# An expert stage that multiplies its second argument in PSUM and feeds the first router weight into its input

### What is the reference?

```python
def _L0_ffn_ref(x, Wg, W1, b1, W2, b2):
    K = 2
    logits = jnp.einsum('btd,de->bte', x, Wg)
    probs = jax.nn.softmax(logits, axis=-1)
    top_p, _top_i = jax.lax.top_k(probs, K)
    top_p = top_p / jnp.sum(top_p, axis=-1, keepdims=True)
    b2_sum = jnp.sum(b2, axis=0)
    out = jnp.zeros_like(x)
    for i in range(K):
        w_in = x * top_p[..., i:i + 1]
        h = jax.nn.gelu(jnp.einsum('btd,edf->ebtf', w_in, W1) + b1[:, None, None, :], approximate=False)
        out = out + jnp.einsum('ebtf,efd->btd', h, W2) + b2_sum
    return out
```

### What does the change do?

- One token group of the expert stage has 448 tokens; there are 7 groups (224 chunks in place of 256).
- VectorE multiplies the normed input by the first router weight once per attention group (`feed`), and the up product is made of that. The second weight is kept as the ratio of second to first.
- In the expert stage VectorE multiplies 448 columns by the ratio, from one PSUM bank to its neighbour. Gelu reads both banks. There are three such pairs of banks; an up product waits until the gelu of the pair's last user has ended.
- Every fourth add of the two halves runs on VectorE, the others on GpSimd.
- In the attention stage ScalarE no longer copies the input and one of the two spread weights; VectorE no longer forms the second weight, and has `feed` in its place.

```diff
@@ attention stage, VectorE and ScalarE @@
+            def feed(dve, g, first_weights):
+                dve.wait_ge(spread_done, 2 * g + 1)
+                here = normed[:, bass.ds(g * T, T)]
+                nc.vector.tensor_tensor(here, ffn_input(g), first_weights, ALU.mult).then_inc(fed_done, 1)
-                def keep_input(g):
-                    act.wait_ge(ffn_x_done, g + 1)
-                    nc.scalar.activation(normed[:, bass.ds(g * T, T)], ffn_x[:, :], ACT.Copy).then_inc(ffn_in_done, 1)
-
-                def keep_scales(g, i):
-                    act.wait_ge(spread_done, 2 * g + i + 1)
-                    nc.scalar.activation(scales[:, bass.ds(g, 1), i * T:i * T + T], psum[:, spread_bank(g, i), 0:T].unsqueeze(1), ACT.Copy).then_inc(scales_done, 1)
+                def keep_ratio(g):
+                    act.wait_ge(spread_done, 2 * g + 2)
+                    nc.scalar.activation(ratios[:, bass.ds(g * T, T)], psum[:, spread_bank(g, 1), 0:T], ACT.Copy).then_inc(ratio_kept, 1)
@@ expert stage @@
-            DEPTH = 4
+            FG = 7
+            FT = TOKENS // FG
+            DEPTH = 3
+            OUTS = 4
+            def before_pair(c):
+                return c - DEPTH if c >= DEPTH else (-2, -1, -3)[c]
+
+            def pair(c):
+                return 2 * (c % DEPTH)
@@ TensorE, up @@
-                    if not (isinstance(g, int) and n < DEPTH):
-                        pe.wait_ge(scaled_done, n - DEPTH + 1)
-                    xs = bass.ds(g * T, T)
-                    to = psum[:, c % DEPTH, 0:T]
+                    if not (first(g) and c < DEPTH):
+                        pe.wait_ge(gelu_done, FC * g + before_pair(c) + 1)
+                    xs = bass.ds(g * FT, FT)
+                    to = psum[:, pair(c), 0:FT]
@@ VectorE @@
                 def scale(g, c):
-                    n = FC * g + c
-                    if c == 0 and isinstance(g, int) and g == LAST:
-                        dve.wait_ge(scales_done, 2 * GROUPS)
-                    dve.wait_ge(up_done, n + 1)
-                    if not (isinstance(g, int) and n < DEPTH):
-                        dve.wait_ge(gelu_done, n - DEPTH + 1)
-                    nc.vector.tensor_tensor(scaled[:, c % DEPTH, :].rearrange("p (i t) -> p i t", i=2),
-                                            psum[:, c % DEPTH, 0:T].unsqueeze(1).broadcast_to([128, 2, T]),
-                                            scales[:, bass.ds(g, 1), :].rearrange("p a (i t) -> p (a i) t", i=2),
+                    dve.wait_ge(up_done, FC * g + c + 1)
+                    at = pair(c)
+                    nc.vector.tensor_tensor(psum[:, at + 1, 0:FT], psum[:, at, 0:FT], ratios[:, bass.ds(g * FT, FT)],
                                             ALU.mult).then_inc(scaled_done, 1)
+
+                def add(g, c):
+                    dve.wait_ge(gelu_done, FC * g + c + 1)
+                    if not (first(g) and c < HIDDEN):
+                        dve.wait_ge(down_done, FC * g + c - HIDDEN + 1)
+                    nc.vector.tensor_tensor(hidden[:, c % HIDDEN, :], act_out[:, c % OUTS, 0, :], act_out[:, c % OUTS, 1, :],
+                                            ALU.add).then_inc(quad_added, 1)
@@ ScalarE @@
                 def gelu(g, c):
-                    n = FC * g + c
-                    act.wait_ge(scaled_done, n + 1)
-                    if not (isinstance(g, int) and n < DEPTH):
-                        act.wait_ge(hidden_done, n - DEPTH + 1)
-                    nc.scalar.activation(act_out[:, c % DEPTH, :], scaled[:, c % DEPTH, :], ACT.Gelu,
+                    act.wait_ge(scaled_done, FC * g + c + 1)
+                    if not (first(g) and c < OUTS):
+                        if closes(c):
+                            act.wait_ge(quad_added, quads(g, c))
+                        else:
+                            act.wait_ge(pool_added, pool_adds(g, c) - (QUAD - 1) + 1)
+                    at = pair(c)
+                    nc.scalar.activation(act_out[:, c % OUTS, :, :], psum[:, at:at + 2, 0:FT], ACT.Gelu,
                                          bias=vec[:, V_B1 + c:V_B1 + c + 1]).then_inc(gelu_done, 1)
```

More of the change, by code:

```diff
@@ L695, in router @@
                     for t in range(4):
-                        mm = pe.matmul(psum[0:QT, X1, 8 * t:8 * t + 8], ffn_x[:, t * QT:t * QT + QT], wg_sb[:, :], start=True, stop=True)
+                        mm = pe.matmul(psum[0:QT, X1, 8 * t:8 * t + 8], ffn_input(g)[:, t * QT:t * QT + QT], wg_sb[:, :], start=True, stop=True)
                     mm.then_inc(router_done, 1)
@@ L924, in norm_ffn @@
                     dve.wait_ge(rstd3_done, g + 1)
-                    if not (known(g) and g == 0):
-                        dve.wait_ge(ffn_in_done, g)
-                    nc.vector.tensor_tensor(ffn_x[:, :], psum[:, X1, 0:T], rstd3[:, :], ALU.mult).then_inc(ffn_x_done, 1)
+                    nc.vector.tensor_tensor(ffn_input(g), psum[:, X1, 0:T], rstd3[:, :], ALU.mult).then_inc(ffn_x_done, 1)
                 def router_top(g):
@@ L1050, in vit_tower @@
             w2_sb = sb("w2_sb", [128, FC, D], F32, own)
[L1051 to L1058, removed]
+            act_out = sb("act_out", [128, OUTS, 2, FT], F32, own)
+            hidden = sb("hidden", [128, HIDDEN, FT], F32, own)
+            hidden_hi = sb("hidden_hi", [128, 2, FT], F32R, own)
+            hidden_lo = sb("hidden_lo", [128, 2, FT], F32R, own)
+            w2_hi = sb("w2_hi", [128, FC // QUAD, D], F32R, own)
+            w2_lo = sb("w2_lo", [128, FC // QUAD, D], F32R, own)
+            result = sb("result", [128, FT], F32, own)
             last_diag = sb("last_diag", [QT, 8, QT], F32, own)
-            W2_PARTS = 8
             w2_in = [sem(f"w2_in{i}") for i in range(W2_PARTS)]
@@ L1077, in vit_tower, with first, closes, quads @@
             SUM = (6, 7)
[L1078 to L1089, removed]
+            SPREAD, SPREAD_AT = 7, 24
+            ADD_LAG, HIGH_LAG, LOW_LAG = 2, 3, 4
+            def first(g):
+                return isinstance(g, int) and g == 0
+            def closes(c):
+                return c % QUAD == QUAD - 1
+            def quads(g, c):
+                return FC // QUAD * g + c // QUAD
+            def pool_adds(g, c):
+                return (FC - FC // QUAD) * g + (QUAD - 1) * (c // QUAD) + c % QUAD
+            def before_pair(c):
+                return c - DEPTH if c >= DEPTH else (-2, -1, -3)[c]
+            def pair(c):
+                return 2 * (c % DEPTH)
             block = own.enter_context(nc.Block())
@@ L1110, in down @@
                         pe.wait_ge(result_done, g - 1)
[L1111 to L1117, removed]
+                    if c == 0 and isinstance(g, int) and g == 1:
+                        pe.wait_ge(ratio_kept, GROUPS)
+                    to = psum[:, SUM[odd], 0:FT]
+                    if closes(c):
+                        w = c // QUAD
+                        if first(g):
+                            pe.wait_ge(w2_lo_done, w + 1)
+                        pe.wait_ge(hidden_lo_done, quads(g, c) + 1)
                         pe.matmul(to, w2_hi[:, w, :], hidden_hi[:, w % 2, :], start=False, stop=False)
@@ L1121, in down, with last_spread @@
                         return
-                    pe.wait_ge(hidden_done, FC * g + c + 1)
-                    if isinstance(g, int) and g == 0 and c % (FC // W2_PARTS) == 0:
+                    pe.wait_ge(pool_added, pool_adds(g, c) + 1)
+                    if first(g) and c % (FC // W2_PARTS) == 0:
                         pe.wait_ge(w2_in[c // (FC // W2_PARTS)], 16)
                     pe.matmul(to, w2_sb[:, c, :], hidden[:, c % HIDDEN, :], start=(c == 0), stop=False).then_inc(down_done, 1)
+                def last_spread(i):
+                    pe.wait_ge(diag_done, 2 * LAST + i + 1)
+                    if i:
+                        pe.wait_ge(fed_done, LAST + 1)
+                    pe.matmul(psum[:, SPREAD, 0:T], ones[0:QT, :], last_diag[:, 4 * i:4 * i + 4, :],
+                              start=True, stop=True).then_inc(spread_done, 1)
                 for c in range(LEAD):
@@ L1130, in _ @@
                     if c == SPREAD_AT:
[L1131 to L1134, removed]
+                        last_spread(0)
+                    if c == SPREAD_AT + 3:
+                        last_spread(1)
                     up(0, c)
                     down(0, c - LEAD, 0)
-                pe.wait_ge(w2_in[W2_PARTS - 1], 16)
-                pe.wait_ge(w2_lo_done, FC // SPLIT_EVERY)
                 def group(g, odd):
@@ L1146, in group @@
                             down(g, c - LEAD, odd)
[L1148 to L1151, removed]
+                group(1, 1)
+                with pe.Fori(2, FG - 2, 2) as g:
+                    group(g, 0)
+                    group(g + 1, 1)
+                group(FG - 1, 0)
                 for c in range(FC - LEAD, FC):
-                    down(GROUPS - 1, c, 1)
+                    down(FG - 1, c, 0)
```

(67 more changed lines are left out.)

90 lines of the change are left out of this document (43 added, 47 removed).

### Where does the old version spend its time?

How to read it: one execution, slowest core, us unless ns; L and a number is a source line. 1 busy time by engine, 2 the same in 40 slices (tenths; PEclk the granted TensorE clock), 3 DMA queues, 4 the chain that set the end, 5 groups by cost and what they waited for, 6 DMA issues and landing times. The chain is left out here.

```text
span 675.4 us, 14545 instructions
## 1 busy us (share of the span) xinstructions
PE 607.7 (90%) x4358; PEld 467.3 (69%) x4390; DVE 538.3 (80%) x882; ACT 486.0 (72%) x820; POOL 498.2 (74%) x471
## 2 busy tenths in 40 slices
PE   2599966899889898998987899999999999999997
PEld 1255535777777777777755678787878878787885
DVE  4332225798888888888866999999999999999996
ACT  0055654677767777677756688888888888888895
POOL 6231113998778787787833789898989999898996
PEclk9699986999999999999997999999999999999999
DMA  8877800000000000000003000000000000000000
GB/s 200 227 195 209 218 22 1 1 2 2 1 2 2 1 1 0 0 0 1 3 2 124 0 2 13 0 13 1 12 0 0 12 0 12 0 12 0 12 1 12
DMA packets 9219, 22.29 MB, mean 33 GB/s; under 512 B 1276, under 2 KB 2428, under 8 KB 9180
## 3 DMA queue, kind: packets, MB, share of 16 engines
q1 hardware_dynamic: 7776, 18.80, 10.2%
q10 hardware_dynamic: 1404, 2.98, 1.8%
HBM read 20.17 MB, written 1.61 MB: 32 GB/s over the span
## 5 line engine op out<-in xcount | busy, mean ns | idle before, releaser
L1275 POOL TENSOR_TENSOR hidden<-act_out 128x392 f32<-128x392 f32 x256 | 276.1, 1096 | 49.6 <-ACT act_out L1233 43.7
L1233 ACT ACTIVATE act_out<-scaled,vec 128x784 f32<-128x784 f32 x256 | 237.7, 946 | 47.6 <-POOL hidden L1275 24.0
L1170 DVE TENSOR_TENSOR scaled<-psum,scales 128x784 f32<-128x784 f32 x256 | 243.6, 969 | 14.8 <-PE psum L1106 9.3
L1125 PE MATMUL psum<-hidden,w_sb 128*128 128x392 f32 x384 | 157.0, 491 | 0.0
L1104 PE MATMUL psum<-f_hi,w_hi 128*128 (+1 forms) x256 | 144.4, 564 | 2.8 <-DVE f_lo L1161 2.2
L1106 PE MATMUL psum<-f_hi,w_lo 128*128 (+1 forms) x256 | 87.8, 343 | 0.0
L1105 PE MATMUL psum<-f_lo,w_hi 128*128 (+1 forms) x256 | 87.6, 342 | 0.0
L884 DVE TENSOR_TENSOR term<-psum,const 128x392 f32<-128x392 f32 x128 | 68.1, 563 | 19.8 <-PE psum L601 18.6
L1125 PEld LDWEIGHTS psum<-hidden,w_sb 128*128 128x128 f32 x384 | 70.3, 188 | 0.8
L1104 PEld LDWEIGHTS psum<-f_hi,w_hi 128*128 128x128 f32 x256 | 48.9, 191 | 30.0 <-DVE f_lo L1161 2.3
L1105 PEld LDWEIGHTS psum<-f_lo,w_hi 128*128 128x128 f32 x256 | 49.1, 192 | 25.8
(11 more groups left out here) (157 smaller groups left out, 1220.8 us busy)
## 6 DMA issues: line engine op xcount, KB each, us to landing
patch<-in_patches SPq DMA_DIRECT2D x28, 367.5 KB, 4.3
shifts<-in_shifted_w SPq DMA_DIRECT2D x4, 600.0 KB, 12.8
scales<-in_w SPq DMA_DIRECT2D x8, 256.0 KB, 4.7
w_sb<-in_w SPq DMA_DIRECT2D x8, 256.0 KB, 5.6
out<-result SPq DMA_DIRECT2D x8, 196.0 KB, 1.9
patch<-in_patches ACTq DMA_DIRECT2D x4, 367.5 KB, 13.3
scales<-in_w_qkv ACTq DMA_DIRECT2D x1, 768.0 KB, 24.8
const<-in_consts ACTq DMA_DIRECT2D x1, 329.5 KB, 21.4
```

The lines of the kernel that those rows point to most:

```text
L1125: pe.matmul(to, w2_sb[:, c, :], hidden[:, c % HIDDEN, :], start=(c == 0), stop=False).then_inc(down_done, 1)
L1170: nc.vector.tensor_tensor(scaled[:, c % DEPTH, :].rearrange("p (i t) -> p i t", i=2), psum[:, c % DEPTH, 0:T].unsqueeze(1).broadcast_to([1 ...
L1233: nc.scalar.activation(act_out[:, c % DEPTH, :], scaled[:, c % DEPTH, :], ACT.Gelu, bias=vec[:, V_B1 + c:V_B1 + c + 1]).then_inc(gelu_done, 1)
L1275: nc.gpsimd.tensor_tensor(hidden[:, c % HIDDEN, :], act_out[:, c % DEPTH, 0:T], act_out[:, c % DEPTH, T:2 * T], ALU.add).then_inc(hidden_d ...
```

### How fast was the old version?

| | before |
|---|---|
| time, median of 3 (lowest to highest) | 679.21 us (676.88 to 681.55) |
| span of the profiled execution | 675.4 us |
| TensorE matmul busy | 607.7 us, 90% |
| VectorE busy | 538.3 us, 80% |
| ScalarE busy | 486.0 us, 72% |
| GpSimd busy | 498.2 us, 74% |
| granted TensorE clock, 415 to 675 us | 1.00 of full speed |
| in the 30 us from 480 on: PE, DVE, ACT, POOL busy | 29.62, 28.78, 24.90, 27.18 us |

### What was expected?

TensorE was taken to set the expert stage's pace, others close behind. 3 to 16 us from 448 columns, most of 7 us of stalls and 0 to 2 us in attention summed to about 12 us off: 667 us, range 655 to 684.

### What happened to the run time?

Run time went up by 1.8%.

The changed kernel takes 691.02 us (median of 4 runs, 687.14 to 692.35) against 678.58 us: a ratio of 1.0183 with a 95% interval of 1.0139 to 1.0227. It is slower by 12.4 us. The traces are of one execution each, and there the span grew from 675.4 to 690.4 us, by 15 us.

A forecast was written before the change was run, and what follows sets the result against it.

The forecast's parts named there:

- Three pairs of banks as the danger: Expert stage: ScalarE becomes the bound, with only three pairs freed by the gelu; a quad held at 5.5 us.
- 1.08 estimated by width: Expert stage: ScalarE's time per chunk in us, four of them plus 0.59 making 4.9 us a quad, just under TensorE.
- The 1 us that the prediction set aside: Expert stage, group's turn: a pair of banks needed again after two chunks; about 1 us may come back each time.
- The 684 us of this case: Whole kernel if ScalarE bounds the expert stage: 56 quads of 5.5 us are 308 us, giving about 684 us.
- Undisturbed cost of the new shape: Expert stage, TensorE: a quad of 5.30 or 5.06 us, 56 quads 297 or 284 us, a gain of 3 to 16 us.
- 0.015 us of each one-pass matmul: Expert stage, TensorE: the part of the 0.18 us between starts that is not columns; it stays or is hidden.
- The float32 product: Expert stage, down product on TensorE: 0.66 us before, about 1.66 ns a column, 0.75 us for 448 columns.
- Stalls: Expert stage: some 7 us of small stalls before; most should go as VectorE and GpSimd work falls.
- The attention stage: ScalarE loses two copies a group and VectorE gains one multiply; a gain of 0 to 2 us.

### Why was the prediction wrong?

**The main cause.** The kernel became slower because VectorE instructions with two SBUF inputs now start just behind a GpSimd instruction and wait until it ends. In the expert stage this is the subtract that forms the low part of every fourth hidden chunk: 0.56 us (median) before, 1.60 us after. In most quads (a quad is four chunks, one of them with such a subtract) it starts at most 0.03 us behind the start of the third of three GpSimd adds that run back to back, and ends 0.48 us behind that add's end. VectorE is in order, so the next scaling (the multiplication by the ratio), the gelu behind it (1.40 us idle) and the matmuls follow late. A quad takes 5.57 us in most places and once per token group 6.73 us, where the matmuls alone need 5.31. With GpSimd's adds cut into two instructions each, and nothing else altered, the subtract's median was 0.63 us, nearly all quads were 5.31 us long, and the kernel took 674.92 us (one run) in place of 691.02. The expert stage fell from 324.1 to 672.9 - 365.6 = 307.3 us.

Who waits goes by who starts first, with few exceptions. In the changed kernel 40 of 46 subtracts from 430 us on start while an add runs, and they wait. In the kernel before 38 of 52 start 0.00 to 0.40 us ahead of an add, take at most 0.66 us, and that add takes 1.09 to 1.46 us in place of 1.03. With the adds cut in two, 33 of 46 start 0.02 to 0.10 us ahead of a half, and the half waits (1.04 to 1.13 us in place of 0.66), on an engine that has the room. So the change turned the order round, by a few hundredths of a microsecond, and the cut did two things: it turned the order back in most quads, and it left less to wait for in the others.

The Trainium skill, page "SBUF — State Buffer", section "SBUF: two separate sides", calls the port pair that VectorE and GpSimd share an exclusive lock: of an operation of VectorE with two SBUF inputs and one of GpSimd that reads SBUF, whichever starts first holds it for the whole instruction, and the other is blocked. By that rule, the trace agrees: the subtract ends 0.48 us behind the add that had started first, whether it takes 1.20, 1.37 or 1.61 us, and no such wait is shown for the scaling, which has one input in PSUM (626 ns mean, at most 633).

**Three pairs of banks as the danger.** The prediction named ScalarE and the pairs freed by the gelu as the way to a slower kernel, with a quad of 5.5 us. Most quads did become 5.57 us long, but that is chance, for the pairs are enough. With the cut adds TensorE keeps its 5.31 us a quad, with the same pairs and the same waits. ScalarE's gelu took 1.01 us, less than the 1.08 estimated by width. The 1 us that the prediction set aside for the pairs at each group's turn is 0.1 us with the cut adds. The 684 us of this case don't follow from its own terms either: 308 us against 300 us and 7 us of stalls would be some 680 us.

**Undisturbed cost of the new shape.** The prediction gave 3 to 16 us to 448 columns, on the ground that 0.015 us of each one-pass matmul was not columns and would stay or vanish. This term is zero. The shortest quad is 4.64 us with 392 columns and 5.31 us with 448, a ratio of 1.144 for 1.143 times the columns, and 64 x 4.64 = 297.0 us stand against 56 x 5.31 = 297.4 us. The float32 product was put at 1.66 ns a column; 0.66 us over 392 columns are 1.68, which changes nothing.

**Stalls.** The prediction let most of the 7 us of stalls go, since VectorE and GpSimd had less to do. This is the step that failed worst: it put the waiting of VectorE and GpSimd for each other at nothing. Their work did fall: in 242 us from 430 us on VectorE is busy 194 us after 227, GpSimd 148 after 221. But beyond its matmuls a token group lost 45.1 - 8 x 5.31 = 2.6 us against 37.8 - 8 x 4.64 = 0.7 us. Between the first and the last group that is 13 us in five groups against 4 us in six; with 1 us less lost in the first group and 2 us more at the stage's start and end, it makes the 10 us by which the expert stage grew. The subtract was priced by width, at 0.72 us, as if its time were its own. The 1.10 us of a GpSimd add, from which 1.26 us were worked out for 448 columns, had waits for VectorE in it: the new adds have a median of 1.15 us. Busy time said nothing of who meets whom. That some adds run on VectorE is not the cause: with all of them back on GpSimd the kernel took 690.61 us and the subtract 1.60 us.

**The attention stage.** It was booked at 0 to 2 us of gain and cost 5 us in the trace (3.2 to 4.5 us in three other runs with the same attention stage). ScalarE's two copies were nearly off the path: with them gone and the new multiplication all but gone too, a group was 0.16 us shorter than before. The multiplication stands in VectorE's queue, with a step of 0.46 us. It also pushes the instruction behind it, which spreads the second router weight onto a diagonal, into a GpSimd add: 1.20 us, where it took 0.64. A group of tokens went from 30.65 to 31.39 us. With the diagonal ahead of the multiplication the diagonal took 0.66 us, but VectorE's next instruction with two SBUF inputs, the low part of the attention probabilities, then 0.92 in place of 0.55, and the group 31.20 us. With GpSimd's adds cut and the multiplication narrowed to one column, which leaves the rest of it out, a group took 30.49 us (31.40 with the adds cut alone) and the kernel 669.85 us.

**What stays open.** Why the new loop brings the subtract just behind the third add, and not just ahead of it, was not worked out; the two starts lie within 0.03 us. Who gets through when one engine waits and the other runs instructions back to back isn't settled. Mostly the waiting one came next, but with the kernel before and its adds cut in two a subtract once took 4.30 us while six more GpSimd halves passed it, and with the changed kernel's adds cut in two one took 1.17 us, passed by a half that started 0.03 us after it. Moving the subtract a chunk later brought it to 0.62 us but saved only about 2 us of the total (689.34 us), since VectorE's own add then met GpSimd (up to 1.57 us) and the down product waited for the later subtract. How much of the 16 us is the subtract's wait itself, and how much the way in which late gelus bunch the adds into bursts of three, was not separated.

### What carries over to other kernels?

When work is moved between VectorE and GpSimd, do not add up busy times alone: look in the timeline for VectorE instructions with two SBUF inputs and GpSimd instructions that overlap. Price the one that starts second with the rest of the other, and ask which of the two engines has room to wait. A margin of a few hundredths of a microsecond can turn with any change of width. If GpSimd has room, shorter GpSimd instructions make the wait shorter and can turn the order; here this was worth 16 us (one run), and where GpSimd had no room the same cut cost 2.2%. Widening a tile gains nothing where the engine's pace grows with the width, so compare the shortest undisturbed period of both shapes first.

### What did the runs show of the hardware that was not expected?

- A VectorE subtract of 448 columns took 1.60 us beside back-to-back GpSimd adds of 448 columns, and 0.63 us beside adds of 224. The profile shows the whole time as the instruction's own and names no wait. The mark is a duration that jumps: 0.62 us when it started ahead of the add, and 1.20, 1.37 or 1.61 us when it started 0.42, 0.26 or at most 0.03 us behind the add's start.
- The loser can be either engine. In the kernel before, a GpSimd add took 1.78 us in place of 1.02 when a VectorE diagonal had started 0.23 us ahead of it and another VectorE instruction with two SBUF inputs followed right behind. With an instruction that reads PSUM between the two, the add took 1.32 us and ended 0.89 us behind the diagonal.
- With GpSimd's adds of the kernel before cut in two, a subtract that mostly took 0.95 us once took 4.30 us, while GpSimd halves of 0.62 us ran back to back.
- Float32r matmuls came every 0.178 us for 392 columns and every 0.203 us for 448, both 0.45 ns a column, with no fixed part to be seen. The figures are worked out: a quad less three chunks of the other kind leaves six one-pass matmuls, (4.64 - 3 x 1.19) / 6 and (5.31 - 3 x 1.365) / 6.
- A GpSimd add of 224 columns took 0.667 us and one of 448 columns 1.146 us (medians). Two halves of 0.667 us are 0.19 us more than the whole.
